# A two-layer graph network on one core: the edge part after the node part, rebuilt with a deeper software pipeline

### What is the reference?

```python
# layer 0, on h = relu(layernorm(x)), D = 128, 8 heads
scores = sum_d(k[src] * q[dst]) / sqrt(d) + edge_weight * W_dis
att    = softmax of scores over the edges of one dst
he     = segment_sum((edge_attr_128 @ Wv) * att, dst)        # most nodes have no edge: he = 0
beta   = sigmoid(concat([he, h, he - h]) @ W_beta)
he     = beta * h + (1 - beta) * he
out    = relu(layernorm(he)*g+b @ W_ff1) @ W_ff2
x      = x + layernorm(out + he)
# layer 1, on h = relu(layernorm(x))
hh   = h @ w_in + b_in
Wij  = (ssp(edge_attr_32 @ w_f1 + b_f1) @ w_f2 + b_f2) * edge_weight
agg  = segment_sum(hh[dst] * Wij, src)                        # ssp = softplus - log 2
x    = x + ssp(agg @ w_o1 + b_o1) @ w_o2 + b_o2
```

### What was edited?

The second part is written anew. Its pipeline is nine steps deep in place of four, and the buffers between its pieces are doubled or made four or eight deep. Rows of pairs of nodes are interleaved, so that one statistics instruction covers two rows and yields mean and variance with no steps to combine them; the second feed-forward matrix has its mean taken out. The first part spills, beside each destination row, its statistics, and the transposed normalized rows `h`, so that the gate is one more matrix product instead of a dot product on DVE. The indices that were computed in each step are computed once at the start, kept for all 49 groups, and written to two tables in DRAM between the first and the second part. Everything that POOL computed in the second part moves to DVE or is dropped. Edges are merged only within a tile of 128: 4 matrix products with 0/1 matrices in place of 16, and each indirect add waits until the one of the tile before has landed, since two tiles may now touch the same row. The same holds for the adds of the third part, where gathers and adds are issued in turn. In the first part `d_xc` has two buffers instead of four.

```diff
-    xd_dram = nc.dram_tensor("xd_dram", [EG * P, T * D], F32, kind="Internal").ap()
+    XW = 2 * T * D + 4 * T
+    XD = XW - T * D
+    xd_dram = nc.dram_tensor("xd_dram", [EG * P, XD], F32, kind="Internal").ap()
     q_dram = nc.dram_tensor("q_dram", [P, EG * R], F32, kind="Internal").ap()
+    h_dram = nc.dram_tensor("h_dram", [P, EG * R], F32, kind="Internal").ap()
+    put_dram = nc.dram_tensor("put_dram", [EG * P, T], I32, kind="Internal").ap()
+    row_dram = nc.dram_tensor("row_dram", [EG * P, 2 * T], F32, kind="Internal").ap()
...
+    for i, index in enumerate((src_col, dst_col, next_col)):
+        sp.dma_start(all_idx[:, i], index.rearrange("(g p) t -> p g t", p=P)).then_inc(idx_all, 16)
...
-        held(sp, sp_passed, f_got[a.slot(U)], a.landed(0, 2 * T))
-        sp.dma_start(spill(xd_dram, at_p), f_x[:, a.slot(2), T:]).then_inc(f_xd_out[a.slot(U)], 16)
+        held(sp, sp_passed, f_xn_done, a.done())
+        sp.dma_start(col_of(xd_dram, at_p), f_xs[:, a.slot(2), T * D:]).then_inc(f_xd_out[a.slot(U)], 16)
+    def f_spill_h(a):
+        at_r = a.row(sp, R)
+        held(sp, sp_passed, f_h_done, a.done())
+        sp.dma_start(h_dram[:, bass.ds(at_r, R)], f_hT[:, 1 + a.slot(2)]).then_inc(f_h_out[a.slot(U)], 16)
...
+    sp.wait_ge(put_all, 3)
+    sp.dma_start(put_dram.rearrange("(g p) t -> p g t", p=P), all_put[:]).then_inc(tables_out, 16)
+    sp.dma_start(row_dram.rearrange("(g p) (a t) -> p g a t", p=P, a=2), all_rows[:]).then_inc(tables_out, 16)
+    sp.wait_ge(tables_out, 32)
...
-        held(pool, pool_passed, d_out_done, a.done(U))
-        pool.tensor_tensor(d_xc[:, k].rearrange("p (q t d) -> p q t d", q=PAIRS, t=2), by_node(d_x[:, k]), c_b_pairs, ALU.add)\
+        held(pool, pool_passed, d_out_done, a.done(2))
...
-    walk(pool, GROUPS, [(EACH, 2, d_base), (SPARSE, 1, f_gathers((0, 1, 2, 3))), (SPARSE, 2, f_gathers((4, 5, 6, 7))),
+    walk(pool, GROUPS, [(EACH, 3, d_base), (SPARSE, 1, f_gathers((0, 1, 2, 3))), (SPARSE, 2, f_gathers((4, 5, 6, 7))),
...
+    dve.wait_ge(idx_all, 48)
+    dve.wait_ge(made_too, 1)
+    dve.tensor_tensor(all_more[:], all_idx[:, 1], all_idx[:, 2], ALU.is_equal)
+    dve.tensor_copy(all_rows[:, :, 0], all_idx[:, 0]).then_inc(put_all, 1)
+    dve.wait_ge(put_all, 1)
+    dve.scalar_tensor_tensor(all_put[:], all_more[:], float(N + 1), all_idx[:, 1], ALU.mult, ALU.add).then_inc(put_all, 1)
+    dve.tensor_tensor(all_rows[:, :, 1], trash[:].rearrange("p (g t) -> p g t", g=1).to_broadcast([P, EG, T]),
+                      all_rows[:, :, 0], ALU.subtract).then_inc(put_all, 1)
...
+    def b_load_sources(a):
+...
+        sp.dma_start(b_src_idx[:, k], col_of(src_col, at_p)).then_inc(b_loaded2[k], 16)
+        sp.dma_start(b_put_idx[:, a.slot(DEEP)], col_of(put_dram, at_p)).then_inc(b_loaded2[k], 16)
+        sp.dma_start(b_rowsf[:, a.slot(DEEP)], row_dram[bass.ds(at_p, P), :].rearrange("p (a t) -> p a t", a=2))\
+          .then_inc(b_loaded2[k], 16)
+        sp.dma_start(b_wc[:, k], col_of(w_col, at_p)).then_inc(b_loaded2[k], 16)
...
-    walk(sp, EG, [(EACH, 0, b_load), (EACH, 7, b_spill_lead)], (1, T))
+    walk(sp, EG, [(EACH, 0, b_load), (EACH, 9, b_spill_lead), (EACH, 4, b_load_sources)], (1, T), ROUND, DEEP)
...
-    def b_add(a):
-        k, s = a.slot(U), a.slot(2)
-        held(pool, pool_passed, b_idx_done, a.done())
-        held(pool, pool_passed, b_totc_done, a.done())
-        held(pool, pool_passed, b_added[a.slot(U, 1)], a.landed(1, T))
-        for j in range(T):
-            pool.indirect_dma_start(agg, bass.IndirectOffsetOnAxis(ap=b_agg_idx[:, k, j:j + 1], axis=0),
-                                    b_tot[:, s, j], None, bounds_check=AGG_ROWS - 1, oob_is_err=True,
-                                    compute_op=ALU.add).then_inc(b_added[k], 16)
-    walk(pool, EG, [(EACH, 2, b_result), (EACH, 2, b_filters), (EACH, 4, b_add), (EACH, 2, b_store),
-                    (EACH, 2, b_before)], (1, T))
...
+    def b_store(j):
+        def step(a):
+            k = a.slot(U)
+            if j == 0:
+                held(pool, pool_passed, b_out_done, a.done())
+                held(pool, pool_passed, b_loaded2[k], a.landed(0, 6))
+            scatter(pool, out, b_put_idx[:, a.slot(DEEP), j:j + 1], b_out[:, k, j * D:(j + 1) * D], N - 1, b_put[k])
+        return step
+    def b_add(j):
+        def step(a):
+            k = a.slot(U)
+            if j == 0:
+                held(pool, pool_passed, b_idx_done, a.done())
+                held(pool, pool_passed, b_totc_done, a.done())
+                held(pool, pool_passed, b_added[T - 1], a.landed(1))
+            else:
+                held(pool, pool_passed, b_added[j - 1], a.landed())
+            added(pool, agg, b_agg_idx[:, k, j:j + 1], b_tot[:, k, j], AGG_ROWS - 1, True, b_added[j])
+        return step
+    walk(pool, EG, [piece for j in range(T) for piece in ((SOLO, 9, b_add(j)), (EACH, 6, b_store(j)))], (1, 6, T), ROUND)
...
-    def c_store(a):
-        k = a.slot(U)
-        held(pool, pool_passed, c_res_done, a.done())
-        held(pool, pool_passed, c_stored[a.slot(U, 1)], a.landed(1, T))
-        for j in range(T):
-            pool.indirect_dma_start(out, bass.IndirectOffsetOnAxis(ap=c_lead[:, k, j:j + 1], axis=0),
-                                    c_res[:, k, j], None, bounds_check=N - 1, oob_is_err=False,
-                                    compute_op=ALU.add).then_inc(c_stored[k], 16)
-    walk(pool, EG, [(EACH, 3, c_store), (EACH, 0, c_gather)], (1, 2, T))
+    for landed in b_added:
...
+    def c_store(j):
+        def step(a):
+            if j == 0:
+                held(pool, pool_passed, c_res_done, a.done())
+                held(pool, pool_passed, c_stored[T - 1], a.landed(1))
+            else:
+                held(pool, pool_passed, c_stored[j - 1], a.landed())
+            added(pool, out, c_lead[:, a.slot(DEEP), j:j + 1], c_res[:, a.slot(U), j], N - 1, False, c_stored[j])
+        return step
+    walk(pool, EG, [piece for j in range(T) for piece in ((SOLO, 3, c_store(j)), (OCTO, 0, c_gather(j)))], (1, 2, T), ROUND)
...
-    def b_mixed(a):
-        s = a.slot(2)
-        dve.wait_ge(b_a_done, a.done())
-        after(dve, b_y_done, a.done(2))
-        for j in range(T):
-            last = dve.scalar_tensor_tensor(b_w[:, s, j], b_u[:, j], b_scale[:, j:j + 1], b_a[:, j],
...
+    def b_mixed(a):
+        s = a.slot(2)
+        dve.wait_ge(b_a_done, a.done())
+        dve.wait_ge(b_u_done, a.done())
+        after(dve, b_un_done, a.done(2))
+        for j in range(T):
+            last = dve.scalar_tensor_tensor(one_of(b_w[:, s], j), b_u[:, s, j], b_beta[:, s, j:j + 1], b_a[:, s, j],
+                                            ALU.mult, ALU.add)
+        last.then_inc(b_w_done, 1)
+        dve.wait_ge(b_w_done, a.done())
+        for q in range(NP):
+            last = dve.bn_stats(b_wbn[:, s, q * 6:(q + 1) * 6], b_w[:, s, q * 2 * D:(q + 1) * 2 * D])
+        last.then_inc(b_wbn_done, 1)
...
+    def b_result(a):
+        s, k = a.slot(2), a.slot(U)
+        rows = rows_of(b_xs[:, a.slot(DEEP)])
+        dve.wait_ge(b_rstdy_done, a.done())
+        after(dve, b_u1_done, a.done(2))
+        for j in range(T):
+            last = dve.scalar_tensor_tensor(one_of(b_x1[:, s], j), one_of(b_y, j), b_rstdy[:, s, j:j + 1], rows[:, j],
+                                            ALU.mult, ALU.add)
+        last.then_inc(b_x1_done, 1)
+        dve.wait_ge(b_x1_done, a.done())
+        for q in range(NP):
+            last = dve.bn_stats(b_zbn[:, s, q * 6:(q + 1) * 6], b_x1[:, s, q * 2 * D:(q + 1) * 2 * D])
+        last.then_inc(b_zbn_done, 1)
...
     def b_sources(a):
         s, k = a.slot(2), a.slot(U)
-        dve.wait_ge(b_loaded[k], a.landed(0, 9))
-        after(dve, b_idx_done, a.done(2))
-        dve.tensor_copy(b_srcf[:, s], b_idx[:, k, 0]).then_inc(b_srcf_done, 1)
-        dve.tensor_tensor(b_more[:], b_idx[:, k, 1], b_idx[:, k, 2], ALU.is_equal).then_inc(b_more_done, 1)
-        dve.wait_ge(b_more_done, a.done())
-        after(dve, b_put[k], a.landed(U, T))
-        dve.scalar_tensor_tensor(b_out_idx[:, k], b_more[:], float(N + 1), b_idx[:, k, 1], ALU.mult, ALU.add)\
-           .then_inc(b_out_idx_done, 1)
-        dve.wait_ge(b_srcf_done, a.done())
+        dve.wait_ge(b_loaded2[k], a.landed(0, 6))
         after(dve, b_tot_done, a.done(2))
-        for j in range(T):
-            last = dve.tensor_scalar(b_eq[:, s, j * R:(j + 1) * R], b_src[:, k], b_srcf[:, s, j:j + 1], None, ALU.is_equal)
-        last.then_inc(b_eq_done, 1)
-    def b_shift(a):
-        s = a.slot(2)
-        b_yst.wait_rstd(dve, a)
-        dve.tensor_tensor(b_nm[:], b_yst.nmean[:, s], b_yst.rstd[:, s], ALU.mult).then_inc(b_nm_done, 1)
-    def b_stats_of_x1(a):
-        dve.wait_ge(b_x1_done, a.done())
-        b_zst.on_vector(dve, a, b_x1)
+        dve.tensor_tensor(b_eq[:, s], b_src[:, k].rearrange("p (j c) -> p j c", j=T),
```

(126 more changed lines are left out.)

371 lines of the change are left out of this document (172 added, 199 removed).

### What did one profiled run look like?

One profiled execution on the slowest core, in us unless ns is written; L12 is line 12 of the kernel. 1 busy time (PEld: TensorE's weight loads), 2 busy tenths in 40 slices (PEclk: granted clock), 3 DMA queues, 4 the chain that ended last, 5 costly groups with the idle time before them and its releaser, 6 DMA issues. The chain is left out here.

```text
span 4273.1 us, 50478 instructions
## 1 busy us (share of the span) xinstructions
PE 2917.2 (68%) x11374; PEld 1994.6 (47%) x11374; DVE 2931.9 (69%) x9721; ACT 1855.3 (43%) x4708; POOL 2140.6 (50%) x1733
## 2 busy tenths in 40 slices
PE   5677677767666677666766588888888887434343
PEld 3444444444444444444443477666666676222221
DVE  6888887877878787878886687777777874111111
ACT  4444444444444443444443455555555553222222
POOL 4433343433333333333331266666666666788887
PEclk9778777877878787877787566566666655555555
DMA  6422222222222222222220233233332321233333
GB/s 230 181 80 73 85 76 66 72 77 70 71 65 84 65 77 65 82 67 77 64 76 32 71 60 67 56 58 65 60 57 57 68 56 17 29 31 31 31 31 29
DMA packets 232544, 289.51 MB, mean 68 GB/s; under 512 B 119233, under 2 KB 145656, under 8 KB 229158
## 3 DMA queue, kind: packets, MB, share of 16 engines
q1 hardware_dynamic: 147078, 198.64, 15.5%
q0 software_dynamic: 81536, 62.76, 10.2%
q10 hardware_dynamic: 3744, 26.36, 1.6%
HBM read 153.61 MB, written 135.74 MB: 68 GB/s over the span
## 5 line engine op out<-in xcount | busy, mean ns | idle before, releaser
L550 POOL TENSOR_TENSOR room<-room,wb_row 128x1024 f32<-128x1024 f32 x98 | 195.1, 1991 | 1317.8 <-DVE room L683 1317.8
L950 PE MATMUL bank<-w_c,room 128*128 128x128 f32 x3136 | 607.9, 375 | 245.2 <-DVE room L731 245.2
L950 PEld LDWEIGHTS bank<-w_c,room 128*128 128x128 f32 x3136 | 584.7, 287 | 256.3 <-issue 256.3
L937 PE MATMUL bank<-room,w_g 128*128 128x512 f32 x784 | 473.5, 735 | 9.9 <-ACT room L848 9.2
L450 POOL DMA_INDIRECT room<-in_x_dram,room x392 | 410.5, 1047 | 104.4 <-issue 98.5
L856 ACT ACTIVATE room<-bank,z_bias 128x512 f32<-128x512 f32 x392 | 246.0, 678 | 452.0 <-PE bank L937 452.0
L925 PE MATMUL bank<-ident,room 128*128 128x128 f32 x784 | 158.0, 336 | 329.4 <-ACT room L840 329.4
L752 DVE SCALAR_TENSOR_TENSOR room<-room 128x128 f32<-128x128 f32 x784 | 216.6, 348 | 213.3 <-ACT room L866 167.7
L731 DVE SCALAR_TENSOR_TENSOR room<-room,bank 128x128 f32<-128x128 f32 x784 | 219.2, 341 | 181.2 <-PE bank L950 181.2
L1120 POOL DMA_INDIRECT agg<-room x196 | 311.2, 1588 | 61.8 <-issue 56.0
L1142 POOL DMA_INDIRECT out_dram<-room x196 | 307.8, 1571 | 66.9 <-issue 58.9
(11 more groups left out here) (192 smaller groups left out, 6614.4 us busy)
## 6 DMA issues: line engine op xcount, KB each, us to landing
room<-in_x_pairs_dram SPq DMA_DIRECT2D x98, 512.0 KB, 4.2
out_dram<-room SPq DMA_DIRECT2D x98, 512.0 KB, 4.6
agg<-zeros ACTq DMA_DIRECT2D x25, 1024.0 KB, 7.5
room<-in_dst_row_dram SPq DMA_DIRECT2D x49, 256.5 KB, 4.1
room<-in_attrT_dram SPq DMA_DIRECT2D x49, 256.0 KB
xd_dram<-room SPq DMA_DIRECT2D x49, 256.0 KB, 2.9
q_dram<-room SPq DMA_DIRECT2D x49, 256.0 KB, 3.1
room<-q_dram SPq DMA_DIRECT2D x49, 256.0 KB, 2.7
```

Source lines behind the costliest of these rows:

```text
L937: last = pe.matmul(bank[:, D_Z + h], w1_g[:, h * P:(h + 1) * P], d_unT[:, e], start=True, stop=True)
L950: last = pe.matmul(tiles(D_O)[:, j], d_rz[:, e * H2 + h, j * P:(j + 1) * P], w2_c[:, h], start=(h == 0), stop=(h == H2 - 1))
```

### How long did it take before?

| | before |
|---|---|
| time, median of 3 runs (range) | 4270.03 us (4256.32 to 4270.79) |
| the profiled execution: its time / its span | 4274.86 us / 4273.1 us |
| mean granted TensorE clock | 0.695 |
| PE / weight load / DVE / ACT / POOL busy | 68% / 47% / 69% / 43% / 50% |
| last part (third), POOL busy of 523.0 us | 417.63 us |
| DMA moved | 289.51 MB, mean 68 GB/s |

### Faster or slower?

The kernel now needs 6.0% more time.

The kernel got slower: 4528.49 us (4514.47 to 4537.81) against 4270.41 us for the kernel before in the same measurement, a ratio of 1.0601 with a 95% interval of 1.0556 to 1.0646. The forecast was 4160 us.

What follows compares the result with a forecast made beforehand. PE was taken to bound the second part and POOL the third: 4270 - 210 (second part) + 70 (chained adds) + 30 (tables) = 4160 us, 8 times in 10 between 4030 and 4270.

Steps and rivals of the forecast that it cites:

- this term: Third part: each add waits for the one before, 14.4 us a group, about 70 us more in all.
- The base, 3.2 to 3.3 us an add: Third part before the change: 3.2 to 3.3 us from one add to the next, with a gather between them.
- this wake-up of 0.3 us: Third part: an add takes 3.3 us to land; with the wake-up 3.6 us were counted.
- the expected gain: Second part: 49 steps of 20 us, about 980, and some 40 us for filling and draining; gains about 210 us.
- PE's busy time fall from 21.4 to 18.8 us a step: Second part: fewer merging products, more gate products and a bias product take PE's busy time from 21.4 to about 18.8 us.
- with nine steps to cover the waits, PE should be almost full: Second part: the nine-step pipeline covers PE's waits, giving steps of 20 us.
- The forecast of 20 us a step: Second part: a step falls from 25.0 to 20 us, with PE almost full.
- the merging products that went: Second part: 12 of 16 merging products go, taking 5.1 of their 6.9 us a step off PE.
- the second set of gate products: Second part: a second set of gate products adds 1.7 us a step on PE.
- the bias product 0.8 as estimated: Second part: an added bias product costs PE an estimated 0.8 us a step.
- 30 us for the tables and the loads of the indices: Two index tables: some 19,000 packets each way at 9 ns, about 15 us each way, 30 in all.
- The way to end slower: Third part: at 5.2 us an add, a group takes 21 us, 390 us more, about 4470 us; slower by over 0.5%: 0.11.

### Why was the prediction wrong?

**What made the kernel slower: each indirect add waits until the one before has landed.** With only that put into the third part of the kernel before, the kernel took 4513.83 us in place of 4278.52, and its third part 855.8 us in place of 639.4; the whole change has 857.9. The forecast had this term and sized it at 70 us where it is 218. It took the landing time of 3.3 us, counted 3.6 us with the wake-up, which leaves 0.3 us for that, and so had 0.3 to 0.4 us an add more than before. Landing was right, 3.4 us. But from one add to the next it took 4.28 us: 0.9 us pass between the landing that the DMA view reports and the next issue. One step that failed is this wake-up of 0.3 us, a third of what it measured. The base, 3.2 to 3.3 us an add, was right: 3.21 us in the steady stretch of the kernel before, 3.16 over all its adds. It stood for another order, though: before, the four adds of a group were issued 1.9 us apart and four gathers followed, so no gather stood between two adds, as the forecast had it. That order did not matter: with a gather between the adds and no wait they came 3.24 us apart. That the error was in the chain and not in the rows that are added is shown by the run with the chain alone, since its indices and its merging were those of before.

The Trainium skill, "DMA: Bandwidth & Descriptors", in the section on the anatomy of one SWDGE transfer, puts about 2.0 us of fixed cost on a transfer and most of that on the receipt from the target memory. The trace is near it: of 3.4 us from issue to landing the issue itself is 1.6, which leaves 1.8; how much of that is the receipt no run here shows. The same page, in its rules for kernel authors, says that an accumulating DMA must not run beside another access to the same bytes; no run here shows what happens if it does, and the wait could not be taken away while two tiles may add to one row.

**What took the expected gain: PE did not fill up.** This is the larger error: the second part was to gain 210 us and lost 8.6, which is 219 us of the miss, where the chain is 148. The forecast had PE's busy time fall from 21.4 to 18.8 us a step, put 1.2 us of idle time beside it because nine steps of depth would cover the waits, and so came to 20 us. Measured were 20.3 us busy and 4.5 idle, 24.8 us, against 25.0 before. The other step that failed is "with nine steps to cover the waits, PE should be almost full". Depth lengthens the distance between pieces of one group; it does not change that each engine runs its pieces in a fixed order. The bias product waited 2.8 us a step for a piece that stood last in DVE's order, the product of the filters with the edge weights, and DVE had itself waited for ACT and ACT for PE in the same step. The gate product waited 1.6 us a step for the copy of the totals, which ACT did only after its last piece of the step before, which in turn waited for PE. Such waits stand in a ring, and the 7.4 us a step that were taken off DVE shorten it only where they lie on it; this is how the waits and the program read, and no run took DVE's work away alone. With the piece on DVE moved forward in its order the step was 21.54 us and the kernel 4382.54 us; with the copy on ACT moved forward too, and done for a group one step younger, the step was 20.12 us, with 18.3 busy and 1.8 idle, and the kernel 4329.40 us. Neither move adds or takes away work. The forecast of 20 us a step was thus what this work can do and not what this order does. The Trainium skill, "PSUM — Partial Sum Buffer", in the section on engine and sequencer instructions, says that matmuls start in program order and that the other engines' queues are strictly first in, first out; the trace agrees, with PE idle for 3.47 us before the bias product while later products stood behind it.

**PE's work counts, as the forecast assumed.** Putting the 12 merging products of a step back made the step 5.6 us longer for 4.9 us of added busy time. The terms of the busy time were sized well: the merging products that went took 4.8 us a step (5.1 forecast), the second set of gate products 1.9 (1.7 forecast), the bias product 0.8 as estimated. With them the busy time should have come to 19.3 us; it was 20.3, because the other products, whose number the change leaves as it was, took 13.6 us a step where they had taken 12.6, at the same mean granted clock of 0.63. The forecast had taken their time as fixed.

**The smaller terms.** The forecast had 30 us for the tables and the loads of the indices, 15 each way; its own working, 19,000 packets of 9 ns on 16 engines, gives 11. The second part starts 26.6 us later. Of that, 19.6 us are the longer gap between the last piece of the first part and the first scan, where the tables are written; the other 7 are less than the first part varies by, since in the run with the chain alone put into the kernel before, which leaves the first part as it was, the second part started 22 us later than in the trace of before, with that gap unchanged. So the writing was sized low and the loads can't be told from nothing, and the sum came out near by luck. Filling gained what draining lost: from the first scan of the second part to the last it took 62 us less, and from the last scan to the third part 165 us in place of 94. Of those 165, 44 us are eleven adds at the end, each waiting for the one before with nothing else left to do, 4.0 us apart.

**What was forecast for the other side.** The way to end slower was named, the chain of adds, with 5.2 us an add and 4470 us in all (its terms add up to 4480). The truth lay between the two sizes, 4.28 us, but the second part's gain was missing as well, so the kernel ended later than even that. A range with its upper end at the time of before had no room for two terms going wrong together.

**What stays open.** After the move of the piece on DVE the busy time of PE fell by 2.0 us a step with no product taken away, while the mean granted clock of the stretch rose from 0.63 to 0.68. That a steadier PE was granted more is what the traces suggest; no run here holds the clock and moves only the wait. For the same reason the 146 us of that move cannot be split cleanly: 1.2 us a step are less idle time, 2.0 are less busy time. The 53 us of the move on ACT are cleaner: busy time and granted clock stayed, 18.3 us and 0.68, and the step lost the 1.4 us of the wait.

### What carries over to other kernels?

Before a chain of dependent DMAs is put into a stage where their issue is the limit, price it from issue to the next issue, not by its landing time: here 4.3 us an add against 3.16 unchained, and it took 218 us. When work is taken off an engine that is not the bottleneck, or a pipeline is made deeper, check the order of the pieces on each engine against the waits of the bottleneck engine; its idle time has to be accounted wait by wait before a gain is booked. A wait that the profile puts down to "issue" may still be a wait for another engine: look at which piece ended just before it ended.

### What did the runs show of the hardware?

A POOL wait that a landing DMA ends cost about 0.9 us from the landing in the DMA view to the next issue with a gather in between (landing 3.4 us, adds 4.3 us apart), and about 0.8 us without one (landing 3.2 us, adds 4.0 us apart), where POOL sat idle 0.3 us between two issues that wait for nothing.

Where the granted clock of a step was higher, PE's busy time fell by more than the step did. Two neighbouring steps of the kernel after, with the same work:

```profile
2923.20:2946.00 22.80, 17.85 (x85) 13.87 (x86) 11.84 (x35) 11.72 (x33) 10.33 (x8) 0.72 0.38 78
2946.00:2972.40 26.40, 22.37 (x85) 17.78 (x85) 11.80 (x35) 11.70 (x32) 10.40 (x8) 0.56 0.31 67
```

At 0.72 PE was busy for 4.5 us less than at 0.56, and the step was 3.6 us shorter; the idle time grew by 0.9. Over 38 steps of that kernel the slower kind (20 of them, mean 0.57) took 26.4 us and the faster (18, mean 0.72) 23.1. The levels are 1.2 and 2.4 GHz, 0.5 and 1.0 of full speed, and a step mixes the two; the third part stood at 0.50 throughout, with PE busy 253 us of 858.
